# A decoder layer: earlier foldings with an earlier weight load, the last butterfly stage summed in PSUM at the end, and three mixing products split over two row groups

### Which function is being tuned?

```python
# recurrent attention: five paths r, w, k, v, g, each with its own mixture of x and its predecessor
delta = shift(x) - x
z = tanh((x + delta * mu_x) @ Wx1).reshape(B, L, 5, 32)
mus = einsum('blnr,nrd->blnd', z, Wx2)          # 5 products, contraction of 32
r = (x + delta * mus[:, :, 0]) @ Wr             # and w, k, v, g in the same way
...
# feed-forward net
def weight_quant(w):
    scale = 1 / clip(mean(abs(w)), EPS)         # the mean of a whole matrix
    return clip(round(w * scale), -1, 1) / scale
inter = silu(act_quant(x) @ weight_quant(w_gate).T) * (act_quant(x) @ weight_quant(w_up).T)
out = act_quant(fwht(inter)) @ weight_quant(w_down).T   # fwht over 2048 columns: a butterfly of 11 stages
```

### What was edited?

The mixing products of v, r and g each write two banks. Before, all four products of a path used the path's one row group; now the two that go to the second bank use a second copy of z and of Wx2, in another row group, and the order alternates between the two groups. ScalarE makes the copies of z: one more tanh for v, two copies for r and g in every turn that has an ahead part. The second copies of Wx2 fill rows of the packed input that were zero.

```diff
+PATH_AGAIN = {"v": 1, "r": 2, "g": 3}
...
+            def mixing(job, path, row, slot, j, a):
+                return mm(job.bank[:, C * a:C * a + C], wx2[row:row + RLO, slot, (2 * j + a) * P:(2 * j + a) * P + P],
+                          zx[row:row + RLO, PATH_N[path], :], start=True, stop=True, tile_position=(row, 0))
...
+            def mus_split(n, path):
+                if path == "v":
+                    pe.wait_ge(s["ztanh"], 2 * n + 2)
+                else:
+                    pe.wait_ge(s["zagain"], 2 * n + "rg".index(path) + 1)
+                places = [(RLO * (PATH_N[path] % 4), PATH_N[path] // 4), (RLO * PATH_AGAIN[path], 1)]
+                jobs = [use("front", n, "mu", path, j) for j in range(2)]
+                for job in jobs:
+                    if job.again:
+                        pe.wait_ge(job.freed, job.before)
+                for a in range(2):
+                    for j, job in enumerate(jobs):
+                        last = mixing(job, path, *places[j], j, a)
+                        if a == 1:
+                            last.then_inc(job.full, 1)
...
             def f_tanh(n):
...
+                    if path == "v":
+                        r = RLO * PATH_AGAIN[path]
+                        ins = f(zx[r:r + RLO, k, :], z, ACT.Tanh)
...
+            def f_again(n):
+                act.wait_ge(*read_out("front", n, "z"))
+                for path in "rg":
+                    k = PATH_N[path]
+                    r, again = RLO * (k % 4), RLO * PATH_AGAIN[path]
+                    f(zx[again:again + RLO, k, :], zx[r:r + RLO, k, :], ACT.Copy).then_inc(s["zagain"], 1)
```

```diff
 k_hadamard, product(j)
+                    if is_last(n):
+                        pe.wait_ge(s["had_minus"], 1)
+                        for a in range(4):
+                            even, odd = (hT[:, j % 2, c * P:c * P + P] for c in (a // 2 * 2, a // 2 * 2 + 1))
+                            mm(ps[:, a * P:a * P + P], even, had, start=True, stop=False)
+                            last = mm(ps[:, a * P:a * P + P], odd, had_minus if a % 2 else had, start=False, stop=True)
...
 VectorE, ending
-                for stage in range(4):
+                for stage in range(3):
                     k_butterfly(n, 0, stage)
                     k_gated(n, 1, range(stage, stage + 1))
-                for stage in range(4):
+                k_gated(n, 1, range(3, 4))
+                for stage in range(3):
                     k_butterfly(n, 1, stage)
                 k_scale_y(n, 0)
+                k_round_y(n, 0)
                 k_out(k, hk, 1)
-                k_round_y(n, 0)
                 k_scale_y(n, 1)
-                k_round_y(n, 1)
+                k_round_last_y(n)
```

```diff
 SyncE
                     ship(6)
+                    sp.wait_ge(s["g_out0"], 16 * (NPAIR // 2))
+                    load_raw(1, 0, 2048, "raw1_first_in")
                     ship(7)
-                    for u in range(2):
-                        sp.wait_ge(s[f"g_out{u}"], 16 * (NPAIR // 2))
-                    load_raw(1, 0, 4096, "raw1_head_in")
+                    sp.wait_ge(s["g_out1"], 16 * (NPAIR // 2))
+                    load_raw(1, 2048, 4096, "raw1_head_in")
...
 TensorE (each in the second turn alone)
+                    fold_values(5)          # ahead of f_reduce 3; was behind it
-                    fold_values(5)
+                    fold_scores(5)          # ahead of f_reduce 4
+                    fold_values(6)          # ahead of f_reduce 5
+                    first_values(7)         # ahead of f_reduce 7
+                    fold_query(7)           # ahead of f_var
-                    fold_values(7)
+                    last_values(7)
+                    fold_scores(7)          # ahead of f_spread; was behind it
...
 VectorE
-                    settle(0, *RAW[0][0])
-                    settle(0, *RAW[0][1])
                     fold(7)
-                    settle(0, *RAW[0][2])
+                    for piece in RAW[0]:
+                        settle(0, *piece)
...
 ScalarE
+                    magnitudes(1, range(0, 2))
                     magnitudes(1, range(4, 8))
-                    magnitudes(1, range(0, 2))
+                    magnitudes(1, range(2, 4))      # ahead of the copy of k
-                    magnitudes(1, range(2, 4))
```

More of the change, by code:

```diff
@@ L287, in halls, with summed, turned_units, stages_done @@
             return last_hh if is_last(n) and i == 0 else hh
+        def summed(n, i):
+            return halls(n, i)[1 if is_last(n) else 0]
+        def turned_units(n, i):
+            return halls(n, i)[0 if is_last(n) else 1]
+        def stages_done(n, i, k):
+            return n * (5 * CT) + (3 if is_last(n) else 5) * i + k
         Use = namedtuple("Use", "bank full freed before again")
@@ L546, in fold_values, with values_of, first_values, last_values @@
             def fold_values(pair):
+                first_values(pair)
+                fold_query(pair)
+                last_values(pair)
+            def values_of(pair):
                 u = pair % 2
                 wox = part(u, "wo").rearrange("p (h n) -> p h n", h=2)
-                wq = part(u, "wq").rearrange("p (h n) -> p h n", h=2)
                 def values(h, bp):
                     job = pair_use(pair, f"v{h}{bp}")
-                    pe.wait_ge(job.freed, job.before)
+                    if job.again:
+                        pe.wait_ge(job.freed, job.before)
                     mm(job.bank[:], vlow[u][:, C * h + bp * P:C * h + bp * P + P], wox[:, h, :], start=True, stop=True
                        ).then_inc(job.full, 1)
+                return values
+            def first_values(pair):
+                values = values_of(pair)
                 pe.wait_ge(*pair_read(pair, "t"))
[L558 to L563, removed]
-                values(0, 1)
+                values(0, 0)
+                values(0, 1)
+            def last_values(pair):
+                values = values_of(pair)
+                values(1, 0)
+                values(1, 1)
+            def fold_query(pair):
+                u = pair % 2
+                wq = part(u, "wq").rearrange("p (h n) -> p h n", h=2)
                 pe.wait_ge(*pair_read(pair, "m"))
@@ L639, in mus @@
                         for path, job in zip(paths, jobs):
[L640 to L644, removed]
+                            last = mixing(job, path, RLO * PATH_N[path], 0, j, a)
                             if a == 1:
                                 last.then_inc(job.full, 1)
+            def mus_split(n, path):
[6 more added lines that the diff above has]
+                for job in jobs:
+                    if job.again:
+                        pe.wait_ge(job.freed, job.before)
+                for a in range(2):
[3 more added lines that the diff above has]
+                            last.then_inc(job.full, 1)
             def project(n, path, name, weight, j, tiles, width=P):
@@ L817, in turned @@
                     for a in range(4):
-                        last = nc.tensor.transpose(ps[:, a * P:a * P + P], halls(n, i)[0][:, (4 * j + a) * P:(4 * j + a) * P + P], ident)
+                        last = nc.tensor.transpose(ps[:, a * P:a * P + P], summed(n, i)[:, (4 * j + a) * P:(4 * j + a) * P + P], ident)
                     last.then_inc(done, 1)
@@ L825, in product @@
                     ps, done = job.bank, job.full
-                    for a in range(4):
-                        last = mm(ps[:, a * P:a * P + P], hT[:, j % 2, a * P:a * P + P], had, start=True, stop=True)
+                    if is_last(n):
+                        pe.wait_ge(s["had_minus"], 1)
[3 more added lines that the diff above has]
+                            last = mm(ps[:, a * P:a * P + P], odd, had_minus if a % 2 else had, start=False, stop=True)
+                    else:
+                        for a in range(4):
+                            last = mm(ps[:, a * P:a * P + P], hT[:, j % 2, a * P:a * P + P], had, start=True, stop=True)
                     last.then_inc(done, 1)
@@ L844, in k_y_turned @@
                 for k in range(2):
+                    if is_last(n) and i == 1 and k == 1:
+                        pe.wait_ge(s["qb_done"], CT * NCH + 1)
                     job = use("back", n, "yT", i, k)
@@ L886, in ending @@
                 k_quantized(n)
+                k_gate_up(n, 0, range(0, 1))
                 k_hadamard(k, 1, range(2, 3))
-                k_gate_up(n, 0, range(0, 4))
+                k_gate_up(n, 0, range(1, 4))
                 k_gate_up(n, 1, range(0, 4))
@@ L1076, in fold_values, with values @@
             def fold_values(pair):
+                values(pair, range(0, 2))
+                fold_query(pair)
+                values(pair, range(2, 4))
+            def values(pair, parts):
                 q, u = pair // 2, pair % 2
-                def values(a):
+                for a in parts:
                     job = pair_use(pair, f"v{a // 2}{a % 2}")
```

(86 more changed lines are left out.)

62 lines of the change are left out of this document (27 added, 35 removed).

### Where does the old version spend its time?

How to read it: one execution, slowest core, us unless ns; L and a number is a source line. 1 busy time by engine, 2 the same in 40 slices (tenths; PEclk the granted TensorE clock), 3 DMA queues, 4 the chain that set the end, 5 groups by cost and what they waited for, 6 DMA issues and landing times.

```text
span 1133.3 us, 14439 instructions
## 1 busy us (share of the span) xinstructions
PE 1045.7 (92%) x5048; PEld 627.0 (55%) x5078; DVE 865.2 (76%) x1499; ACT 585.8 (52%) x1267; POOL 314.8 (28%) x212
## 2 busy tenths in 40 slices
PE   6998798499999999999999999999999999989785
PEld 3675456334765466645773468447754666335544
DVE  3448666986789878887898779977897778856694
ACT  3383356564564456454645464454644563457454
POOL 0115222441215411452045213622153114401000
PEclk9999897799999999999999999999999999989898
DMA  9998767342007210522035202620172005222001
GB/s 354 411 343 250 228 184 299 77 127 75 19 20 186 90 42 19 131 93 93 8 95 141 93 1 56 186 75 20 23 183 103 10 19 138 86 75 75 1 1 38
DMA packets 64279, 126.52 MB, mean 112 GB/s; under 512 B 6352, under 2 KB 39504, under 8 KB 60240
## 3 DMA queue, kind: packets, MB, share of 16 engines
q1 hardware_dynamic: 62192, 110.92, 31.9%
q10 hardware_dynamic: 2016, 14.68, 3.7%
HBM read 71.05 MB, written 20.97 MB: 81 GB/s over the span
## 4 chain that ended last, share of the span: by engine, by line
PE 70%; DVE 16%; ACT 6%; DMA 3%; issue 3%; POOL 2%; SPq 0%; DVEq 0%; ACTq 0%; POOLq 0%
PE bank L515 36%; PE bank L827 6%; PE bank L781 5%; PE bank L642 5%; PE bank L860 4%; DVE work L1717 4%; PE bank L554 3%; PE bank L702 3%; DVE work L1735 2%; PE bank L818 2%; POOL work L2141 2%; DVE work L1846 1%; DVE work L1847 1%; DVE wf L1571 1%; DVE work L1637 1%
## 5 line engine op out<-in xcount | busy, mean ns | idle before, releaser
L515 PE MATMUL bank<-work,wp 128*128 128x256 f32 (+2 forms) x960 | 223.9, 388 | 4.2 <-DVE work L1637 2.3
L515 PEld LDWEIGHTS bank<-work,wp 128*128 128x128 f32 (+2 forms) x960 | 173.0, 184 | 47.9 <-issue 11.5
L2127 POOL TENSOR_TENSOR work<-work 128x1024 f32<-128x1024 f32 x60 | 145.0, 2417 | 115.5 <-DMA work<-work 115.5
L2118 POOL TENSOR_TENSOR work<-work 128x512 f32<-128x512 f32 x64 | 69.6, 1108 | 372.1 <-DVE work L1664 372.1
L1717 DVE TENSOR_TENSOR_SCAN work<-bank,work 128x256 f32<-128x256 f32 x240 | 161.2, 733 | 9.7 <-POOL work L2127 3.5
L781 PE MATMUL bank<-gv,work 128*128 128x512 f32 x256 | 122.5, 617 | 4.2 <-ACT work L1246 4.2
L515 PE MATMUL bank<-wf,work 128*128 128x512 bf16 x496 | 113.3, 379 | 6.4 <-DVE work L1830 2.2
L515 PE MATMUL bank<-gv,work 128*128 128x512 f32 x256 | 117.2, 602 | 0.0
L1234 ACT ACTIVATE work<-bank,st 128x64 f32<-128x64 f32 x256 | 76.4, 324 | 66.2 <-DVE st L1780 65.8
L515 PEld LDWEIGHTS bank<-wf,work 128*128 128x128 bf16 x512 | 47.9, 98 | 68.5 <-DVE work L1830 5.8
L827 PE MATMUL bank<-wp,work 128*128 128x128 f32 x512 | 71.8, 290 | 12.4 <-ACT work L1279 12.4
(11 more groups left out here) (165 smaller groups left out, 1619.8 us busy)
## 6 DMA issues: line engine op xcount, KB each, us to landing
work<-work SPq DMA_DIRECT2D x240, 128.0 KB, 2.5
gv<-g_scratch SPq DMA_DIRECT2D x16, 1024.0 KB, 5.7
gv<-v_scratch ACTq DMA_DIRECT2D x14, 1024.0 KB, 5.0
wf<-in_pairs SPq DMA_DIRECT2D x7, 1792.0 KB, 9.2
v_scratch<-wf SPq DMA_DIRECT2D x64, 128.0 KB, 6.9
g_scratch<-gv SPq DMA_DIRECT2D x8, 1024.0 KB, 8.7
xin<-in_x SPq DMA_DIRECT2D x8, 512.0 KB, 4.6
work<-in_ffn SPq DMA_DIRECT2D x1, 4096.0 KB, 27.3
```

Source lines behind the costliest of these rows:

```text
L515: last = mm(dst, l, r, start=(n == 0), stop=(n == len(pairs_) - 1), **kw)
L2118: g.tensor_tensor(a, a, xT[:, 2 * j:2 * j + 2, 1:C + 1], ALU.add).then_inc(s["mixed"], 1)
L2127: g.tensor_tensor(kv, kv, kT[:, m, :].unsqueeze(1).to_broadcast([P, 4, C]), ALU.mult).then_inc(s["kv_ready"], 1)
```

### How fast was the old version?

| | |
|---|---|
| time, median of 3 runs (lowest to highest) | 1130.86 us (1130.09 to 1133.39) |
| profiled execution: its own time / its span | 1135.06 us / 1133.3 us |
| busy: TensorE, VectorE, ScalarE, GpSimd | 1045.7, 865.2, 585.8, 314.8 us |
| chain of work that ended last, by engine | TensorE 70%, VectorE 16%, ScalarE 6%, DMA 3%, issue 3%, GpSimd 2% |
| of that chain, the mixing products (line 642) | 5.1% |
| of that chain, the Hadamard products (line 827) | 5.5% |
| start of the first scores product of a full turn, from turn to turn | 473.10 us, 593.31 us |
| VectorE's fourth butterfly stage in one full turn (two halves) | 424.83 to 427.3 us |
| second butterfly of that turn on VectorE | 440.94 to 450.5 us, without a gap |

### What was predicted before the run?

TensorE was taken to bound most of a turn. Savings of 8 us (six full turns), 2 us (first and last), 6 us (second turn) and 4 us (end) sum to 20 us, giving 1111 us, range 1102 to 1121 us.

### Did it help?

Change in run time: -2.9%.

The kernel after takes 1098.79 us (median of 4 runs, 1097.84 to 1099.53), the kernel before 1130.47 us beside it (4 runs, 1128.92 to 1133.39). The ratio is 0.9713 with an interval of 0.9698 to 0.9729: 31.7 us faster, outside the predicted range of 1102 to 1121 us. The profiled execution after took 1098.3 us, its span is 1096.5 us.

What follows compares the result with a forecast made beforehand.

Steps and rivals of the forecast that it cites:

- the split's gain in a full turn: TensorE's mixing of v, r and g: 3 us less work per chunk, of which about 1.3 us comes back per full turn.
- the places where the ending gains: At the end: VectorE loses two half-stages of butterfly, 2.4 us each; maxima overlap better; TensorE's wait of 5.89 us is filled.
- the term for the second turn: Second turn: folding 7 ahead of VectorE's settling (some 4 us), half of matrix 1's head loaded earlier; 6 us saved.
- The six full turns, 8 us foreseen: Split mixing in six full turns: v's 1.0 us less the tanh's share, some 0.3 us at each of two transposes.
- First and last turn, 2 us foreseen: Split mixing of v, r and g in the first and last turn: 2 us saved.
- The ending, 4 us foreseen: End of the kernel: less butterfly work and a filled TensorE wait, less doubled products' 2.1 us per half: 4 us saved.

### Why was the prediction wrong?

The prediction said 1111 us (range 1102 to 1121), a gain of 20 us, and the kernel took 1098.79 us, a gain of 31.7 us. The direction, the split's gain in a full turn, and the places where the ending gains were right. The step that failed is the term for the second turn: 6 us for a weight matrix that is loaded and summed earlier. It measured 17.3 us.

**The main cause of the outcome is the second turn.** With its changes alone the kernel took 1112.61 us beside 1129.93 us (ratio 0.9834 [0.9799, 0.9868]), against 5.7 us for the split mixing alone and 5.1 us for the ending alone. The three add up to 28.1 us of the 31.7 us, within what the intervals leave; that the rest is a gain of the parts together isn't shown.

**What the 6 us left out.** The prediction looked at one chain: folding 7 (the last of the folded cross-attention weights) leaves late, so the head of weight matrix 1 is summed late, and VectorE's 4 us of settling (rounding matrix 0) stood ahead. It gave the foldings' new places no price of their own on TensorE and did not count the piece of matrix 2 at all.

- With the foldings' places alone changed, the kernel was 10.4 us faster. Ahead of the first output product, TensorE stood at selectors (small products of the scan, whose input VectorE makes) for 2.84, 2.84 and 3.01 us, with foldings behind them in its order. Behind the first of these waits it ran four of the folding's records in 3.68 us, where they take 1.98 us. With the foldings ahead of the selectors two waits are left, 2.02 and 1.83 us, and the stretch from the start to the first output product took 150.24 us, where kernels with the old places took 157.27 to 160.04 us. The granted clock from 80 us on rose from 0.89 to 0.95; a kernel with the old places and a clock of 0.93 still took 157.27 us. The same kernel lets folding 7 go ahead of VectorE's settling, which the prediction did count. Its own share was not run by itself, but folding 7 left 7.9 us earlier and TensorE reached the output product 7.2 us earlier, so nearly all of it came with TensorE's earlier arrival.
- With the loads of matrix 1, its sums and roundings, and matrix 2's piece alone changed, it was 7.8 us faster, and 4.6 us without that piece. So the part of the term that was reasoned from the load is near the 6 us foreseen. The piece itself had stood between two units of the next scan with 2.69 + 3.33 us of VectorE's time; without it the distance of these units fell from 11.3 to 5.3 us, and the stretch between two output products by 3.7 us. The 3.2 us between the two timed kernels say the same, but are not clear of the noise.

**The six full turns, 8 us foreseen.** The traces give 1.3 us each, 7.8 us. The reasoning held too: splitting the mixing of paths v, r and g over two row groups made the eight records of each fall from 1.99 to 1.13 us, and the two sets of transposes behind them, which had started without a gap, now wait 0.48 and 0.40 us for VectorE's butterfly. So of a saving of 2.6 us in TensorE's three paths half is given back.

**First and last turn, 2 us foreseen.** The last turn has no mixing products at all; beside the six full turns it is the first and the second that have some. In the first turn a new loss meets the gain: the extra tanh and the copies of z hold up a folding's copy, for which TensorE waits 1.31 us, and it waits 0.87 us more for the second of v's banks. Counted from the start of that folding, the pair w and k begins 9.00 us later with all changes and 7.56 us later before. With the split alone the kernel gained 5.7 us in the timed runs, less than its full turns' 7.8 us. How much of the difference is this wait and how much the spread of the ten runs, 7 us, stays open.

**The ending, 4 us foreseen.** With the ending alone changed the kernel was 5.1 us faster. That the two are close is in part luck. The doubled products, which the prediction had at 2.1 us for each half of the chunk, cost an estimated 3.6 us for each half at the upper clock (four groups that take 1.78 us instead of 0.89 us). The clock was no term of the sum: TensorE was busy for 115.54 us in the last stretch, and for 117.63 us with all changes, against 115.24 us in a kernel with the old ending, at a granted clock of 0.98 instead of 0.91. Where TensorE had waited 5.89 us, it now waits 0.93 us at most. Which of the ending's changes brings how much was not separated.

### What carries over to other kernels?

When a change moves work ahead of an instruction that waits, give the wait its own price: the idle time in front of it and, where they are seen, the slow products behind it. Here the two were the larger part of what the second turn gave. Look also for small work of a busy engine between two links of its own chain, such as two scan units; handed to an engine with time to spare, 6.0 us of such work shortened the stretch by 3.7 us here. And before a stretch of one profile is used as a base, look whether that execution is a usual one: here the same code took 118.71 us in one profile and 115.02 us in another.

### What was not expected of the hardware?

A product that is made two, accumulated in PSUM, takes twice the time at the same clock: 1.78 us instead of 0.89 us for a group of four blocks, without a gap. Yet with eight such groups in the last stretch TensorE was busy for 115.54 us there (117.63 us with all changes), and for 115.24 us without them. The undoubled products behind a wait of 5.89 us had taken 2.08 us for eight records, where others take 1.06 us. TensorE's two levels are 1.2 and 2.4 GHz; a granted clock of 0.91 in this stretch is a mean of both, and 0.98 is nearly always the upper one.

Behind one and the same wait the clock is not always the same. After 2.84 us at a selector four records took 3.68 us in one profile and 1.99 us in another.
